# A graph network's MLP and last pass, unrolled under a timetable

## What was changed

The MLP and the last pass are no longer loops. Each is a list of steps with an engine, an estimated duration and what they wait for; `timetable` orders them for each engine and hands out the eight PSUM banks. Slot groups and node groups stand in one list (in the last pass the slots are spread among the nodes). All 25 slot groups' y and 30 of the 98 node groups' y stay in SBUF (`kept_rows`); the other 68 go through DRAM as before, by a ring of ten buffers. VectorE, not ScalarE, copies y out of PSUM. In the last pass TensorE adds 2x (a product with twice the identity) and relu(y) less its row mean (a product with I - 1/128) in PSUM; ScalarE squares the sum, VectorE adds up the squares, ScalarE takes the root, VectorE inverts it and scales three quarters of the rows, ScalarE the fourth. GpSimd only scatters: a slot group waits until as many node groups have been stored as its largest destination needs (`need_i`, computed at the start from the sorted destinations and loaded into a register). SyncE counts the stores that have landed, in order (`done`). The loop helpers, their phase set-ups and starting credits are dropped.

```diff
+ch.after(nc.vector.tensor_copy(top_f[:, :], top_i[:, :]))          # the last slot of each group
+ch.after(nc.vector.tensor_scalar(top_f, top_f, float(N - 1), 1.0 / GC, ALU.min, ALU.mult))
+ch.after(nc.vector.tensor_scalar(top_f, top_f, 1.0, float(NG), ALU.add, ALU.min))
+ch.after(nc.vector.tensor_copy(need_i[:, :], top_f[:, :]))
...
-        in_flight(4, 2, "G t1 t2 t3 t4")
-        mlp(EG, False)
-        mlp(NG, True)
+        UT, KEPT_OF, KEPT_AT = 5, 10, (0, 3, 6)
+        slots_first = list(range(NG, NG + EG)) + list(range(NG))
+        spread_out = sorted(range(NG + EG), key=lambda g: (g + 0.5) / NG if g < NG else (g - NG + 0.25) / EG)
+        kept = {g: n for n, g in enumerate([g for g in range(NG + EG) if g >= NG or g % KEPT_OF in KEPT_AT])}
+        for i, g in enumerate(slots_first):
+            add((m, "load", i), "SP", 0.4, i - 9, (m, "T", i - UT), lag=3.6)
+            add((m, "T", i), "PE", 0.65, i, (m, "load", i), fills=1)
+            add((m, "cols", i), "ACT", 0.6, i, (m, "T", i), (m, "hid1", i - UT), empties=["T"])
+            add((m, "hid0", i), "PE", 0.86, i, (m, "cols", i), fills=1)
+            add((m, "hid1", i), "PE", 0.86, i, (m, "hid0", i), fills=1)
+            add((m, "relu0", i), "ACT", 0.68, i, (m, "hid0", i), (m, "y", i - UT), empties=["hid0"])
+            add((m, "relu1", i), "ACT", 0.68, i, (m, "hid1", i), (m, "relu0", i), empties=["hid1"])
+            add((m, "y", i), "PE", 1.73, i, (m, "relu1", i), fills=1)
+            add((m, "copy", i), "DVE", 1.5, i, (m, "y", i), *before, empties=["y"])
+            if g not in kept:
+                add((m, "store", i), "SP", 0.4, i, (m, "copy", i), lag=3.6)
...
-        in_flight(7, 1, "Dn O t0 t1 t3")
-        last_norm(NG, True)
-        last_norm(EG, False)
+        for i, g in enumerate(spread_out):
+            if g not in kept:
+                add((l_, "loady", i), "SP", 0.4, i - 9, *before, lag=3.6)
+            add((l_, "loadx", i), "SP", 0.4, i - 9, (l_, "sum", i - UX), lag=3.6)
+            add((l_, "relu", i), "ACT", 0.6, i, (l_, "loady", i))
+            add((l_, "sum", i), "PE", 2.0, i, (l_, "relu", i), (l_, "loadx", i), fills=1)
+            add((l_, "square", i), "ACT", 0.6, i, (l_, "sum", i))
+            add((l_, "var", i), "DVE", 0.8, i, (l_, "square", i))
+            add((l_, "std", i), "ACT", 0.28, i, (l_, "var", i))
+            add((l_, "inv", i), "DVE", 0.2, i, (l_, "std", i))
+            add((l_, "upper", i), "DVE", 0.9, i, (l_, "inv", i))
+            add((l_, "lower", i), "ACT", 0.41, i, (l_, "upper", i), empties=["sum"])
+            if g < NG:
+                add((l_, "out", i), "SP", 0.4, i, (l_, "lower", i), lag=3.6)
+                add((l_, "done", i), "SP", 0.1, i, (l_, "out", i), *([(l_, "done", at[g - 1])] if g else []))
+            else:
+                add((l_, "scatter", i), "POOL", 5.0, i, (l_, "lower", i), *([(l_, "scatter", at[g - 1])] if g > NG else []))
...
+    # SP, "done"
+    sp.wait_ge(S(f"rows_out{g % UY}"), S.at(f"rows_out{g % UY}", 16 * (g // UY + 1)))
+    sp.nop().then_inc(S("nodes_out"), 1)
+    # POOL, "scatter" of slot group k
+    need = pool.value_load(need_i[0:1, k:k + 1], min_val=1, max_val=NG)
+    pool.wait_ge(S("nodes_out"), need + S.base["nodes_out"] if S.base["nodes_out"] else need)
+    for j in range(4):
+        nc.gpsimd.indirect_dma_start(out=out, in_=y_rows(k + NG)[1][:, j, :], ...)
+    # PE, "sum"
+    nc.tensor.matmul(psum[b], twice, xR[u], start=True, stop=False)
+    for j in range(J):
+        nc.tensor.matmul(psum[b][0:P, j * D:(j + 1) * D], y_rows(g)[0][:, j * P:(j + 1) * P], off_mean, start=False, stop=True)
```

More of the change, by code:

```diff
@@ L534, in _ @@
                     sp.dma_start(nT[:, :], as_tiles(sorted_dst, 1)).then_inc(S("tiles_in"), 16)
+                    with nc.allow_non_contiguous_dma(reason="last slot of each group"):
+                        sp.dma_start(top_i[:, :], sorted_dst[0:EP].rearrange("(k w) -> w k", w=GC)[GC - 1:GC, :]).then_inc(S("tiles_in"), 16)
                     sp.dma_start(pT[1:ET, :], sorted_dst[127:EP - 1].rearrange("(t p) -> t p",
@@ L633, in build @@
[L633 to L663, removed]
@@ L672, in shape @@
             return (TP, TJ) if dense and isinstance(k, int) and k >= NF else (128, 4)
[L674 to L724, removed]
         def transposes(src, bank, P=128, J=4):
@@ L756, in feature_major @@
             return ins
[L758 to L797, removed]
@@ new lines, in rows_of, with ordinals @@
+        def rows_of(nodes, slots, g):
+            if g >= NG:
+                return slot_rows(slots, g - NG)
+            P, J = extent(g)
+            return nodes[g * GC:g * GC + P * J, :].rearrange("(p j) d -> p j d", j=J)
+        def ordinals(order):
+            count, n_th = {}, {}
+            for engine in order:
+                for key in order[engine]:
+                    count[key[1]] = count.get(key[1], 0) + 1
+                    n_th[key] = count[key[1]]
+            return n_th
@@ new lines, in build @@
+        kept_rows = sb("kept_rows", [128, len(kept), GC])
+        ring_y = [sb(f"ring_y{u}", [128, GC]) for u in range(10)]
+        UY = len(ring_y)
+        loose = {g: n for n, g in enumerate([g for g in spread_out if g not in kept])}
+        loose_mlp = {g: n for n, g in enumerate([g for g in slots_first if g not in kept])}
+        work = {}
+        for i, g in enumerate(slots_first):
+            m = "mlp"
+            add((m, "load", i), "SP", 0.4, i - 9, (m, "T", i - UT), lag=3.6)
[6 more added lines that the diff above has]
+            add((m, "y", i), "PE", 1.73, i, (m, "relu1", i), fills=1)
+            before = [(m, "store", slots_first.index(g_)) for g_ in loose_mlp if loose_mlp[g_] == loose_mlp.get(g, 0) - UY]
+            add((m, "copy", i), "DVE", 1.5, i, (m, "y", i), *before, empties=["y"])
+            if g not in kept:
+                add((m, "store", i), "SP", 0.4, i, (m, "copy", i), lag=3.6)
@@ new lines, in build, with tmp, y_of @@
+        order, bank = timetable(work, 8)
+        with ExitStack() as part:
+            def tmp(name, shape, dt=F32):
+                return part.enter_context(nc.sbuf_tensor(name, shape, dt))
+            zR = [tmp(f"z_rows{u}", [128, 4, D]) for u in range(UT)]
+            zT, h0, h1 = ([tmp(f"{n}{u}", [128, GC]) for u in range(UT)] for n in ("z_cols", "hidden0_", "hidden1_"))
+            def y_of(g):
+                return kept_rows[:, kept[g], :] if g in kept else ring_y[loose_mlp[g] % UY][:, :]
@@ L2286, in _ @@
-                    steps(sp, 3, groups, stage, (1, load))
-                    for u in range(min(U, groups)):
-                        sp.wait_ge(S(f"stored{u}"), S.at(f"stored{u}", 16 * len(range(u, groups, U))))
+                    for _, step, i in order["SP"]:
+                        g, u = slots_first[i], i % UT
+                        P, J = extent(g)
+                        if step == "load":
+                            if i >= UT:
+                                b, n = bank["mlp", "T", i - UT][0]
+                                sp.wait_ge(S(f"y_filled{b}"), S.at(f"y_filled{b}", n))
+                            sp.dma_start(zR[u][0:P, 0:J, :], rows_of(x3_nodes, z_slots, g)).then_inc(S(f"z_in{u}"), 16)
+                        else:
+                            b, n = bank["mlp", "y", i][0]
+                            sp.wait_ge(S(f"y_drained{b}"), S.at(f"y_drained{b}", n))
+                            sp.dma_start(y_cols[:, g * GC:g * GC + P * J], y_of(g)[:, 0:P * J]).then_inc(S(f"y_out{loose_mlp[g] % UY}"), 16)
@@ L2308, in _ @@
-                    steps(pe, 3, groups, stage)
+                    for _, step, i in order["PE"]:
+                        g, u = slots_first[i], i % UT
+                        P, J = extent(g)
+                        b, n = bank["mlp", step, i][0]
+                        if n > 1:
+                            pe.wait_ge(S(f"y_drained{b}"), S.at(f"y_drained{b}", n - 1))
+                        if step == "T":
+                            pe.wait_ge(S(f"z_in{u}"), S.at(f"z_in{u}", 16 * (i // UT + 1)))
+                            ins = transposes(zR[u], psum[b], P, J)
+                        elif step == "y":
+                            for half in ("hid0", "hid1"):
+                                b2, n2 = bank["mlp", half, i][0]
+                                pe.wait_ge(S(f"y_drained{b2}"), S.at(f"y_drained{b2}", n2))
+                            ins = feature_major(psum[b], [(h0[u], V2[:, 0, :]), (h1[u], V2[:, 1, :])], P * J)
+                        else:
+                            b2, n2 = bank["mlp", "T", i][0]
+                            pe.wait_ge(S(f"y_drained{b2}"), S.at(f"y_drained{b2}", n2))
+                            ins = feature_major(psum[b], [(zT[u], (V1 if g >= NG else V1n)[:, int(step[3]), :])], P * J)
+                        ins.then_inc(S(f"y_filled{b}"), 1)
@@ L2333, in _ @@
-                    steps(act, 3, groups, stage)
```

(167 more changed lines are left out.)

203 lines of the change are left out of this document (17 added, 186 removed).

## The program it belongs to

```python
z = (1.0 + eps) * h + aggr                      # aggr: sum over incoming edges
z = jax.nn.relu(_batchnorm(z @ W1, g1, b1))     # 128 -> 256
z = z @ W2                                      # 256 -> 128
z = jax.nn.relu(_batchnorm(z, g2, b2))
return z + h
...
x = _layernorm(x + _L3_gnn_ref(x, ...), axis=-1)   # the layernorm of 2 h + relu(...)
```

## Baseline

| | before |
|---|---|
| time, median of 3 runs | 3821.36 us (3820.89 to 3828.54) |
| the profiled execution's time | 3817.62 us |
| its span in the trace | 3816.0 us |
| mean granted TensorE clock | 0.886 |
| busy: TensorE / VectorE / ScalarE / GpSimd | 2850.5 / 2349.3 / 2394.2 / 1936.1 us |
| mean transfer rate | 148 GB/s |

### Profiler output for the unedited kernel

How to read it: one execution, slowest core, us unless ns; L and a number is a source line. 1 busy time by engine, 2 the same in 40 slices (tenths; PEclk the granted TensorE clock), 3 DMA queues, 4 the chain that set the end, 5 groups by cost and what they waited for, 6 DMA issues and landing times. The chain is left out here.

```text
span 3816.0 us, 54739 instructions
## 1 busy us (share of the span) xinstructions
PE 2850.5 (75%) x14958; PEld 2019.6 (53%) x14958; DVE 2349.3 (62%) x7073; ACT 2394.2 (63%) x5237; POOL 1936.1 (51%) x1983
## 2 busy tenths in 40 slices
PE   0398678899667878887999999877769999933310
PEld 0276456788545555565767667655544444423210
DVE  2687545566878777878676777777531111178741
ACT  0277577667457766666777777777525666678831
POOL 0287667566636556464587867752620000034476
PEclk9999899899889988888999999989869999955555
DMA  3375596666742212122465656563743343479840
GB/s 99 88 212 135 140 276 180 186 183 190 196 132 67 70 53 75 53 65 60 122 202 168 190 169 193 165 173 102 210 126 124 123 132 132 128 268 311 266 132 32
DMA packets 679693, 565.27 MB, mean 148 GB/s; under 512 B 59873, under 2 KB 549957, under 8 KB 679297
## 3 DMA queue, kind: packets, MB, share of 16 engines
q1 hardware_dynamic: 634644, 484.76, 42.1%
q0 software_dynamic: 44800, 77.54, 7.9%
HBM read 348.25 MB, written 221.79 MB: 149 GB/s over the span
## 5 line engine op out<-in xcount | busy, mean ns | idle before, releaser
L1215 POOL DMA_INDIRECT arena<-mpn_table,idx x400 | 437.3, 1093 | 127.5 <-issue 113.8
L1202 ACT ACTIVATE dense_x<-dense_rows,dense_shift,dense_rstd 128x128 f32<-128x128 f32 x880 | 359.8, 486 | 23.2 <-DVE dense_shift L1195 20.5
L730 PE MATMUL bank<-ident,arena 128*128 128x128 f32 x1700 | 262.5, 292 | 110.7 <-DMA arena<-mpn_table,idx 22.8
L2341 DVE BATCH_NORM_STATS2 ystat<-t 128x512 f32 (+2 forms) x123 | 85.2, 693 | 421.2 <-ACT t L2331 421.2
L1911 DVE TENSOR_TENSOR arena<-arena 128x512 f32<-128x512 f32 x350 | 282.3, 813 | 89.6 <-ACT arena L1727 52.5
L736 PE MATMUL bank<-ident,t 128*128 128x128 f32 x492 | 118.5, 421 | 285.2 <-ACT t L2463 285.0
L730 PEld LDWEIGHTS bank<-ident,arena 128*128 128x128 f32 x1700 | 209.8, 151 | 177.2 <-issue 120.9
L1721 ACT COPY arena<-bank 128x512 f32<-128x512 f32 x375 | 211.3, 582 | 133.2 <-PE bank L730 75.8
L1916 DVE TENSOR_TENSOR_SCAN arena<-arena 128x512 f32<-128x512 f32 x192 | 267.1, 1391 | 27.7 <-ACT arena L1727 20.2
L795 ACT ACTIVATE O<-t,shift,rstd 128x128 f32<-128x128 f32 x492 | 199.3, 480 | 121.7 <-POOL shift L782 121.7
L755 PE MATMUL bank<-t,V 128*128 128x512 f32 (+1 forms) x592 | 268.3, 599 | 7.4 <-ACT t L2322 7.4
(11 more groups left out here) (288 smaller groups left out, 8153.1 us busy)
## 6 DMA issues: line engine op xcount, KB each, us to landing
arena<-keep_row SPq DMA_DIRECT2D x225, 256.0 KB
mpn_table<-arena SPq DMA_DIRECT2D x150, 256.0 KB, 3.0
arena<-gcn_table SPq DMA_DIRECT2D x125, 256.0 KB, 4.2
y_cols<-t SPq DMA_DIRECT2D x122, 256.0 KB, 2.1
t<-y_cols SPq DMA_DIRECT2D x122, 256.0 KB, 4.3
gcn_table<-arena SPq DMA_DIRECT2D x100, 256.0 KB, 3.6
arena<-mpn_table SPq DMA_DIRECT2D x100, 256.0 KB
dense_rows<-in_x SPq DMA_DIRECT2D x97, 256.0 KB, 3.7
```

Of the source, the lines that this page charges most:

```text
L730: ins = nc.tensor.transpose(bank[:, j * P:(j + 1) * P], src[0:P, j, :], ident[0:P, 0:P])
L1202: ins = nc.scalar.activation(to[0:P, j, :], rows_[0:P, j, :], ACTF.Identity, bias=shift[:, j:j + 1], scale=rstd[:, j:j + 1])
L1215: return nc.gpsimd.indirect_dma_start(out=to, out_offset=None, in_=frm, in_offset=bass.IndirectOffsetOnAxis(ap=index, axis=0))
```

## On the chip

The edit saved 4.3% of the run time.

The kernel takes 3657.34 us (3654.65 to 3659.19) where it took 3823.98 us (3820.89 to 3828.54): the ratio is 0.9568 over four executions of each, with a 95% interval of 0.9553 to 0.9584, or 166.6 us less. The two profiled executions have spans of 3816.0 and 3656.9 us, 159.1 us apart, and this difference can be split by stretch.

The account below looks back on a forecast made before the run. It took TensorE to bound the MLP and transfers the last pass's nodes, with slots behind them. The pass falling from about 445 to 315 us, 8 us from the MLP and a few from set-ups gave 3676 us, 8 in 10 between 3630 and 3745.

Parts of the forecast that it names:

- That scatters could run beside the nodes: Last pass: scatters, 97.0 us and 22.3 us of issue gaps, run beside the nodes; only the last waits for all rows.
- the last pass would be the place of the gain: Last pass, nodes and slots together: it gets most of the gain, falling from about 445 to 315 us.
- the forecast that the MLP would gain 8 us: MLP: the same matmuls stay, only the drain between slot and node loops and their ends go, perhaps 8 us.
- the bound by bytes: Last pass: nodes bound by transfers; 314 tiles of 256 KB, 82 MB, at 301 GB/s take 273 us.
- the 42 us of allowances: Last pass: 300 us allowed over the 273 us of transfers for imperfect overlap, plus 15 us for filling and last scatter.
- allowance needed for SyncE: Last pass: SyncE waits for each store before going on, one reason for allowing 300 us; no size of its own.
- The estimate of TensorE's share: Last pass: a 512-column product and four of 128 columns, about 1.8 us a group at full clock, 221 us.
- its four terms: Last pass, ScalarE: relu 0.75, square 0.58, root 0.3, quarter copy 0.40 us; told as about 2.1 us a group, 258 us.
- The way to a slower end: Last pass: TensorE's clock stays at 0.52, 3.6 us a group, pass 458 us, time 3834 us; chance of slower 0.04.

## Review

### Why the prediction was right on the time and wrong on two of its steps

The main cause of the measured outcome lies in the last pass, which fell from 447.7 to 269.3 us: GpSimd's scatters of the 25 slot groups now run beside the 98 node groups instead of behind them. Taking the gains back one after the other gives the parts. With the slot groups put behind the nodes again the pass took 349.3 us, so hiding the scatters is worth 80.0 us. With 30 node groups' y no longer kept in SBUF as well it took 356.6 us, another 7.2 (12.0 when taken back alone). The remaining 91.1 us to the kernel before lie in the rest of the change: the new way of forming and norming the rows, the slots' y in SBUF and the unrolled order.

The traces of that last run and of the kernel before split these 91.1 us. The node groups, with the same three transfers a group, took 226.3 us instead of 254.4. The break between the nodes and the first scatter, in which the loop over the nodes ran empty before the loop over the slots began, took 2.9 us instead of 20.2. The slot groups took 127.4 us instead of 173.1, as GpSimd has only scatters there: before, in 175 us, it spent 32.0 us on roots, shifts and index copies (22.6, 4.4 and 5.0) and waited 22.2 us for those copies. How much of the nodes' 28 us belongs to the arithmetic and how much to the order was not separated. Against all this stands the MLP, 18.7 us longer.

That scatters could run beside the nodes, and that the last pass would be the place of the gain, was right. The scatters cost 97.1 us after as before (97.0), 4.8 us a group with their gaps, and only the last group's, from 3642.0 to 3646.8 us, come behind the last node's store.

The step that failed first is the forecast that the MLP would gain 8 us because its matmuls stay and the drain between its two loops goes. It lost 18.7 us: the forecast had put at nothing the time in which TensorE waits for a result under the new order. The timetable counts 0.68 us for a relu and nothing between engines. So between a group's second W1 half and its W2 product it put one W1 half (0.86 us) in every second group, and in the others the transposes of two groups, which it counts 1.3 us and which are over sooner. The trace shows 0.2 us from the matmuls' end to the relu's start, 0.78 us for the relu and 0.1 us to the load of the weights, 1.08 us, and TensorE stands still for the difference, some 0.26 us a group, in the stage where it is the limit. With a lag of 0.4 us behind ScalarE's steps in the timetable the MLP took 491.6 instead of 523.0 us and the kernel 3638.75 us; it was then 12.7 us shorter than before the change, so the gain that was forecast was there to be had. The new order also alternates less between the products, and what that alone is worth was not separated. The 0.68 us is the spacing of relus in a row, not the time until a result can be used. The Trainium skill, in "ScalarE: Activation LUTs", section "What ACT_TABLE_LOAD costs", states for an ACTIVATE with immediate scale and bias 186 ns and 0.833 ns per column, 93 ns more for each operand read per partition, and an overlap of 93 ns between neighbours. For 512 columns and two such operands that is 799 ns, or 706 ns from one start to the next, an estimate from that page; the trace agrees with 777 ns in the MLP and 799 ns in the last pass before, and, less closely, with 0.67 us from a relu's start to that of the next instruction (3108.38 to 3109.05).

The second failed step is the bound by bytes. The node groups of the last pass were read as bound by transfers from a share of 0.90 at 301 GB/s, and this rate was taken as the ceiling: 273 us for 82 MB, 315 with allowances. The pass took 269.3 us: its filling and its middle ran at 320 GB/s, which paid for an end at 211 GB/s, and the 42 us of allowances were not needed. With the slots behind the nodes and only the slots' y kept, the nodes moved the same three tiles a group at 346 GB/s, so 301 GB/s was no ceiling. In the middle of the nodes before the change ScalarE was busy 199.75 us of 220, waited the other 20.2 us for the shift from GpSimd, and never waited for a load. The Trainium skill warns of this reading in "Perfetto Trace Analysis", section "Identifying the Most-Contended Engine": for transfers one should go by bandwidth, as the occupancy of 16 engines misleads. The trace agrees, though the two are not far apart here: the share went from 0.90 to 1.00 while the rate went from 299 to 346 GB/s, 11% against 16%.

Nor was an allowance needed for SyncE, which waits for each store to land. With the stores counted 8.4 us later in the timetable its waits for landings fell from 71.7 to 1.3 us and the pass by only 3.3 us, less than the 3.6 us by which an unchanged last pass differed from one execution to another; waits for ScalarE's results, 103.4 us instead of 46.0, took most of their place.

The estimate of TensorE's share was right: about 1.8 us a group was forecast, and 178.99 us for about 98 groups (983 matmuls, ten a group) are 1.82. ScalarE's was too large: its four terms add up to 2.03 us and were told as about 2.1, and 164.24 us for those groups are 1.7, as neighbours overlap. The way to a slower end, a clock that stays at 0.52, did not come: with TensorE busy 179 of 200 us the granted clock was 1.00.

So the forecast of 145 us less came near the measured 166.6 because a pass forecast some 46 us too long (315 against 269) and an MLP forecast 27 us too short (8 us gained against 18.7 lost) offset each other: that the number came so near is luck. What paces the last pass now is not settled: transfers at a share of 0.97, TensorE at 179 of 200 us and ScalarE at 164 are all near. Taking SyncE's waits for landings away and putting a lag of 0.3 us behind the engines' steps moved it by 3.3 and 0.9 us, within chance, and 7.9 MB more by 12.0; the engines' waits for one another stayed under that lag, so the order is not ruled out.

### What to carry to other kernels

Where a short stage is limited by one engine and the long one beside it by others, interleave them and let a counter guard the few orders that matter; look first that the engine to be hidden has no part in the other stage's chain. When an order is fixed from estimated durations, give each step the time until its result can be used by another engine, not the spacing of such steps in a row: in the MLP, where the limiting engine waits for that result, it was worth 31 us, and a like lag in the last pass 0.9 us. Read a transfer share near 1 together with the rate, and ask whether an engine is just as full before calling a stage bound by bytes.

### What the runs showed of the hardware

A transfer share of 0.90 at 299 GB/s was not full: the last pass also ran at 320 GB/s with a share of 0.97, 336 with 0.99 and 346 with 1.00. Up to 0.97 the rate went about in step with the share (332 and 330 GB/s for a full share), and a little ahead of it beyond (346). TensorE was busy 179 of 200 us in the last pass after, at a granted clock of 1.00 (2.4 GHz), and 98.6 of 270 us in the nodes of the last pass before, at 0.52. A result of TensorE reached the next product of TensorE by way of a relu on ScalarE in 1.08 us, of which the relu took 0.78.
